# Experts' first scatter-adds ordered by constant waits, with no empty transfers ahead of them

## The diff under test

The four indirect DMAs that added zeros to unused rows in attention's fourth step, one for each of the four semaphores `sent`, are gone, and with them the wait for them ahead of send 0 and the 16 that they gave each semaphore. The value `behind` was added to a count that they kept above zero. Sends 1 to 4 now wait by a constant until the send in front has landed; from send 5 on, `behind` decides as before. The wait for `behind` itself (`ordered`) stands ahead of send 5.

```diff
-            def empty_sends():
-                pool.wait_ge(fill_ready, 1)
-                for u in range(SENDS):
-                    stand_alone(pool)
-                    pool.indirect_dma_start(
-                        out=z_d, out_offset=bass.IndirectOffsetOnAxis(ap=fill_u[:, u, X_IDX:X_IDX + 1], axis=0),
-                        in_=fill[:, u, 0:D], in_offset=None, compute_op=ALU.add).then_inc(sent[u], 16)
...
-                if at.known and at.b == 3:
-                    empty_sends()
...
         def sent_before(u, turn):
-            return turn * (RING // SENDS) + u // SENDS + 1
+            return turn * (RING // SENDS) + u // SENDS
...
             for u in range(SENDS):
-                eng.wait_ge(sent[u], 16 + 16 * len(range(u, NT, SENDS)))
+                eng.wait_ge(sent[u], 16 * len(range(u, NT, SENDS)))
...
                 if not (isinstance(t, int) and t < 2):
                     two = turn + (u - 2) // RING
                     pool.wait_ge(sent[(u - 2) % SENDS], sent_before((u - 2) % RING, two) * 16 + 16)
-                if not (isinstance(t, int) and t == 0):
+                if isinstance(t, int) and 0 < t <= SENDS:
+                    pool.wait_ge(sent[t - 1], 16)
+                elif not (isinstance(t, int) and t == 0):
                     extra = pool.value_load(...)
...
             after()
-            for done in sent:
-                pool.wait_ge(done, 16)
-            pool.wait_ge(ordered, 1)
             pool.wait_ge(sum_begun[0], 16 * BEGUN)
             pool.wait_ge(sum_begun[1], 16 * (NG - BEGUN))
             for t in range(LATE):
+                if t == SENDS + 1:
+                    pool.wait_ge(ordered, 1)
                 send(t, t % RING, t // RING)
                 late(t)
```

More of the change, by code:

```diff
@@ L672, in build @@
         xr_u = xr[:].bitcast(U32)
-        fill_u = fill[:].bitcast(U32)
         lg = sb("lg", [P, GB, E])
```

## The computation

```python
x = x + tanh(g_xattn) * attention(layernorm(x), ctx, ctx, mask)    # x: 32 x 128 x 128
h = layernorm(x)
probs = softmax(h @ gate_w)                     # 8 experts
w, idx = top_k(probs, 2); w = w / w.sum(-1)
for i in range(8):
    wi = where(idx == i, w, 0).sum(-1)
    out += (silu(h @ w1[i]) * (h @ w3[i])) @ w2[i] * wi     # 128 -> 512 -> 128
x = x + tanh(g_ffn) * out
```

## Where the time went without the edit

| | |
|---|---|
| median of 3 runs | 455.29 us (454.5 to 456.39) |
| profiled execution, its own time | 454.01 us |
| its span | 452.3 us |
| mean granted TensorE clock | 0.975 |
| PE busy | 403.5 us (89%) |
| DVE busy | 297.0 us (66%) |
| ACT busy | 238.4 us (53%) |
| POOL (GpSimd) busy | 263.7 us (58%) |
| sends, L1848 | 71, 1637 ns each |
| scatters, L1379 | 64, 1016 ns each |

### One profiled run, no edit

How to read it: one execution, slowest core, us unless ns; L and a number is a source line. 1 busy time by engine, 2 the same in 40 slices (tenths; PEclk the granted TensorE clock), 3 DMA queues, 4 the chain that set the end, 5 groups by cost and what they waited for, 6 DMA issues and landing times.

```text
span 452.3 us, 14359 instructions
## 1 busy us (share of the span) xinstructions
PE 403.5 (89%) x4547; PEld 359.5 (79%) x4548; DVE 297.0 (66%) x801; ACT 238.4 (53%) x564; POOL 263.7 (58%) x318
## 2 busy tenths in 40 slices
PE   2979979999899999998888999999999999999950
PEld 1666758878777778776678999999999999999940
DVE  4966797798788788889658568755545455454410
ACT  3758506657676677757575444444444444444420
POOL 5844544753746546373746878865566566666660
PEclk9989979999999999999999999999999999999995
DMA  7964447655756666678222433333543343433325
GB/s 214 285 126 88 99 90 179 110 107 121 167 129 167 146 128 158 119 174 230 59 66 71 67 52 56 61 55 56 71 69 48 48 57 47 58 47 42 30 23 191
DMA packets 75358, 46.49 MB, mean 103 GB/s; under 512 B 8672, under 2 KB 72066, under 8 KB 75138
## 3 DMA queue, kind: packets, MB, share of 16 engines
q1 hardware_dynamic: 59072, 34.84, 33.9%
q0 software_dynamic: 12848, 9.18, 15.7%
q10 hardware_dynamic: 3392, 1.88, 1.7%
HBM read 18.12 MB, written 14.46 MB: 72 GB/s over the span
## 4 chain that ended last, share of the span: by engine, by line
PE 72%; DVE 11%; issue 5%; ACT 4%; DMA 2%; POOL 2%; POOLq 1%; DVEq 0%; SPq 0%; ACTq 0%
PE ps_scores L1723 26%; PE ps_max_scores L1731 13%; PE ps_values L915 8%; PE ps_max_scores L871 7%; PE ps_scores L901 5%; PE ps_max_scores L855 3%; PE ps_scores L855 2%; DVE rsplit L1154 2%; POOL sums_scratch L1848 2%; PE ps_out L939 2%; DMA xs<-in_x_dram 2%; PE ps_values L1714 2%; DVE qkf L573 1%; PE ps_values L924 1%; ACT w_all L479 1%
## 5 line engine op out<-in xcount | busy, mean ns | idle before, releaser
L1848 POOL DMA_INDIRECT sums_scratch<-va,xg x71 | 116.2, 1637 | 61.6 <-issue 29.6
L1723 PE MATMUL ps_scores<-xgT,qs 128*128 128x128 f32 x1136 | 139.0, 275 | 0.6 <-issue 0.3
L1723 PEld LDWEIGHTS ps_scores<-xgT,qs 128*128 128x128 f32 x1136 | 132.5, 192 | 1.4 <-issue 0.9
L1811 DVE TENSOR_TENSOR qs<-qs,ps_scores 128x512 f32<-128x512 f32 x71 | 48.8, 687 | 74.8 <-PE ps_scores L1723 70.9
L1154 DVE TENSOR_REDUCE rsplit<-ps_max_scores 128x4 f32<-128x512 f32 x128 | 85.0, 684 | 15.8 <-PE ps_max_scores L855 13.7
L1379 POOL DMA_INDIRECT expert_rows_scratch<-xr,pos x64 | 65.0, 1016 | 27.5 <-issue 13.0
L1731 PE MATMUL ps_max_scores<-w_all,qs 128*128 x568 | 75.4, 276 | 2.2 <-DVE qs L1811 1.4
L1731 PEld LDWEIGHTS ps_max_scores<-w_all,qs 128*128 128x128 f32 x568 | 69.0, 192 | 2.9 <-issue 2.8
L1050 ACT ACTIVATE pT<-ps_scores 128x1024 f32<-128x1024 f32 x64 | 62.0, 1022 | 17.5 <-PE ps_scores L855 17.4
L1771 ACT ACTIVATE qs<-ps_scores 128x512 f32<-128x512 f32 x71 | 42.4, 597 | 33.5 <-PE ps_scores L1723 33.5
L1672 DVE COPY qs<-w_all 128x1024 f32 x71 | 51.6, 727 | 11.0 <-issue 4.7
(11 more groups left out here) (219 smaller groups left out, 536.6 us busy)
## 6 DMA issues: line engine op xcount, KB each, us to landing
qs<-w_all SPq DMA_DIRECT2D x96, 64.0 KB
ks<-w_all SPq DMA_DIRECT2D x96, 64.0 KB
w_all<-in_L_ffn_w_dram SPq DMA_DIRECT2D x24, 256.0 KB
xg<-expert_rows_scratch SPq DMA_DIRECT2D x71, 65.0 KB, 1.9
xs<-in_x_dram SPq DMA_DIRECT2D x4, 512.0 KB, 5.9
sums_scratch<-xs SPq DMA_DIRECT2D x8, 256.0 KB, 3.6
sums_scratch<-va,xg POOLq DMA_INDIRECT x71
expert_rows_scratch<-fill SPq DMA_DIRECT2D x16, 65.0 KB, 3.9
```

What stands on the lines that cost most here:

```text
L1723: ins = nc.tensor.matmul(bank[u % 2][:, c * P:(c + 1) * P], w13[:, u % 2, n, c * P:(c + 1) * P], xgT[:], start=True, stop=True)
L1811: nc.vector.tensor_tensor(hidT[:, u % 2], act_s[:, u % 2], ps_b[u % 2], ALU.mult).then_inc(hid_ready, 1)
L1848: pool.indirect_dma_start(out=z_d, out_offset=bass.IndirectOffsetOnAxis(ap=xg_u[:, u, X_IDX:X_IDX + 1], axis=0), in_=yt[:, u], in_offset=N ...
```

## Expected

The prediction took TensorE to bind the experts, with send delays reaching it at tile 33. It summed 455.3 + 3.8 (later sends) - 0.6 (removed work) = 458.5 us, took 458.2 for a possibly earlier landing, range 455.4 to 460.6.

## Timing with the edit

Change in run time: +0.81%.

| | before | after |
|---|---|---|
| median, runs of the two kernels taken together | 453.82 us (27 runs) | 457.75 us (27 runs) |
| ratio after / before, 95% interval | | 1.0081 [1.0059, 1.0103] |
| profiled execution, its own time | 454.01 us | 455.52 us |
| its span | 452.3 us | 453.8 us |
| mean granted TensorE clock | 0.975 | 0.971 |

The change costs 0.81%, about 3.7 us. The ratio is formed from the fast runs of the two kernels and is not the quotient of their medians, which would be 1.0087 here and lies up to 0.3% from the ratio in the experiments. The profiled execution of the changed kernel is one of its quick ones (its runs reach from 455.09 to 462.64 us), so the traces are read for single steps and the ratio for the size.

What follows compares the result with a forecast made beforehand.

Steps and rivals of the forecast that it cites:

- Step 1: In the experts: TensorE binds, at about 2.79 us a tile, except once, at tile 33, where it waits for GpSimd.
- Step 2: At tile 33: send 20's delay passes through load 32 and the fill stores; loads from 33 on come about 3.8 us later.
- Step 3: At sends 1 to 4: waiting for the landing in front makes four steps of 4.15 us, 16.6 for 12.8, 3.8 us more.
- The single row: Profile row of one send that waits for the landing in front: it starts 4.15 us after that send (352.60 - 348.45).
- Step 4: In attention: removing four empty sends saves 0.3 us, and removing the four waits ahead of send 0 as much; 0.6 us together.
- TensorE is not waiting for GpSimd there: In attention, 82.2 to 89.6 us: empty sends occupy GpSimd without holding TensorE, so their removal was given only 0.3 us.
- The way to the other side: At sends 1 to 4: landing within about 3.3 us, covered by the scatter, leaves only 0.6 us saved, 454.7 us; no separate chance.

## Looking back

### Why the prediction was right in its number and wrong in what it said binds

**The cause.** A send is the indirect DMA with which GpSimd adds one tile's results to the sums in DRAM; there are 71, numbered from 0. Sends 1 to 4 now each wait until the one in front has landed, which puts send 4 back by 4.2 us (it starts 17.0 us after send 0, before it was 12.8), and all later sends stand on it. The row of sends ends the kernel, so the delay ends in the time. With those four waits alone taken away the kernel took 452.17 us where the kernel before took 454.57 (ratio 0.9967); with them alone added to the kernel before it took 458.27 (1.0078); with two of the four 455.59 against 454.95 (1.0009). The whole change measured 1.0081, about 3.7 us.

What follows send 4 takes 179 to 182 us in every kernel, with and without the waits. The spread, 3 us between single executions, is nearly as large as the effect, so the table shows where the delay arises, and the size is taken from the ratios. From the traces, us:

| kernel | this execution took | send 0 starts | send 0 to 4 | send 4 to 70 | send 70 to the end |
|---|---|---|---|---|---|
| before | 454.01 | 246.8 | 12.8 | 180.2 | 12.5 |
| after | 455.52 | 245.2 | 17.0 | 179.1 | 12.6 |
| no constant waits | 451.85 | 244.6 | 12.9 | 180.5 | 12.2 |
| before, with the four waits added | 462.38 | 248.2 | 18.9 | 181.2 | 12.3 |
| two constant waits | 457.22 | 245.8 | 15.0 | 182.1 | 12.7 |
| after, fill stores early | 456.87 | 246.1 | 17.0 | 179.6 | 12.5 |
| the same, TensorE's work cut | 455.44 | 244.3 | 16.8 | 180.2 | 12.4 |
| before, fill stores early | 453.76 | 246.1 | 13.2 | 180.4 | 12.4 |

"Fill stores early": the eight stores of padding rows, which stand between the loads of tiles 32 and 33, are issued ahead of loads 29 to 32 instead.

**Step 1, that TensorE binds the experts with 2.79 us a tile: wrong.** In the changed kernel with the stores early, TensorE's work was cut by 19 us, so that its tiles came every 2.51 us for most of the way. The last result was there 13.2 us sooner, the sends still took 180.2 us from send 4 to send 70, and the time stayed (456.48 us, and 457.56 us with the whole work). The row of sends binds there: GpSimd's 1.6 us for each, and the landing of earlier ones that it must wait for. For the kernel before this is read from its trace and not from a cut: each send starts 1.85 us or more after its result was written, where 0.76 us is enough for one that starts on its result. It isn't the pace that decides, as 66 tiles of 2.79 us are 184 us and the sends need 180; in the kernel before the sends start 9 us behind their results, fall back to 14 us behind by send 14, and catch up from there without quite reaching them. The margin at the end is about 1 us, so TensorE, 89% busy, looks like the bound. The chain of waits that ends last misleads too: in the kernel with the stores early it gives TensorE's two product lines 73% of the experts' stretch, though every result there lies 6.5 us or more before its send. Perfetto Trace Analysis, a page of the Trainium skill, says under Identifying the Most-Contended Engine to find the bottleneck by occupancy, for TensorE by its throughput and by the share of its weight loads in place of its busy share. Here the weight loads stood at 79% and TensorE's own row at 89%, GpSimd's at 58%, and the cut showed that TensorE wasn't what bound in the kernel with the stores early; the measurement decides.

**Step 2, that the delay reaches TensorE through the load of tile 32, the fill stores and the loads of tiles 33 on, which come 3.8 us late, and is paid there: it happens in part, and the cost doesn't need it.** TensorE's wait for the rows of tile 33 did grow, from 0.52 to 3.21 us, and the granted clock fell behind it. The loads came 1.35 us later, not 3.8: send 0 started 1.6 us earlier, and sends 4 to 20 took 48.1 us in place of 49.6, which the prediction had ruled out. Whether that is more than chance is open, as with the waits added to the kernel before they took 49.6 again. With the fill stores moved up TensorE waited for no rows at all, and the kernel still took 457.56 us against 454.57 (1.0076). The same move in the kernel before gave 0.9996. In the changed kernel both paths arrive together, with sends 66 to 68 only 0.8 to 0.9 us behind their results, so TensorE's lateness may add to single long executions; on the whole it adds nothing that shows (1.0081 with it, 1.0076 without).

**Step 3, four steps of 4.15 us each in place of 3.2, 3.8 us more in all: right.** Measured 4.0 to 4.4 us a step, 4.2 us more in all. In time, the waits cost 3.5 us with the empty sends kept and 5.2 without them, by the ratios, each with 1.4 to 1.5 us to either side. The single row that the size rested on was a fair one. DMA: Bandwidth & Descriptors, a page of the Trainium skill, puts a transfer issued from GpSimd at about 2.0 us plus its bytes at 436 GB/s, most of the fixed part being the confirmation of the last write (section on the anatomy of such a DMA). For the 65 KB of a send that would be 2.2 us, an estimate from that page. The trace of the changed kernel has more: 3.4 us from a send's start to its landing (median of 71, 3.1 to 4.6), and another 0.8 us until the send that waits for it starts. The measurement decides.

**Step 4, 0.6 us for the removed work: not settled.** Without the waits the removal was worth 1.5 us (452.17 us, ratio 0.9967, 0.4 to 2.6 us); with the waits in both kernels it was worth nothing (1.0081 against 1.0078, with 1.7 us to either side). Both leave room for 0.6. "TensorE is not waiting for GpSimd there" held, but the traces show that the empty sends cost attention something. They held up GpSimd's next addition until 89 us, so that two additions ran one behind the other, and the second met a small VectorE operation on the way to TensorE. That operation took 1.42 us in the kernel before:

```profile
91.21 1.42 DVE L1170 TENSOR_TENSOR rsplit<-rsplit 128x16 f32<-128x16 f32 x1
```

and after the change, on a timeline 0.8 us ahead:

```profile
90.37 0.55 DVE L1169 TENSOR_TENSOR rsplit<-rsplit 128x16 f32<-128x16 f32 x1
```

The GPSIMD Engine Reference of the Trainium skill says in its specifications that GpSimd shares its SBUF interfaces with VectorE, and contends with VectorE operations of two SBUF inputs. The trace agrees: this one has two, its median over 32 is 0.18 us, and it took 1.42 us while a GpSimd copy and a GpSimd addition ran. In all three traces with empty sends attention's step there took 5.5 to 5.6 us, in all five without them 4.9 to 5.0. That makes 0.6 us, and the shorter gap ahead of send 0 (1.20 to 1.01 us) 0.2 more. No run isolates that operation.

**The way to the other side, a landing of 3.3 us that the scatter between covers: it didn't come.** The landing itself was near that, 3.4 us at the median. What the argument left out is the 0.8 us that pass between a landing and the start of the send that waits for it (landing at 438.60, start at 439.39), so even the shortest pair took 4.0 us, and the scatter covers only 3.2.

So the sum, 455.3 + 3.8 - 0.6, was met (ratio 1.0081, 3.7 us) with a delay 0.4 us too small by the traces and a saving that isn't known to better than a microsecond, and with the right delay handed to the wrong bearer. That the number held all the same is in part luck: the delay of the sends ends in the time without the path that the prediction sent it on.

### What to carry to other kernels

Take an engine's queue as a row of its own: if each of its items starts later after its input was ready than it would have to, all the way to the end, that row sets the end, however low its busy share and however full another engine looks. Here 6.5 us and more with the stores early was a clear case, 1.85 us against the 0.76 us needed a narrow one; a chain of waits that jumps to TensorE at each result can hide this. A wait added anywhere in such a row costs what nothing beside it covers, at its head too: here a step of 4.2 us instead of the 3.2 that send and scatter took anyway. Where two paths arrive together, a trace can't say which is paid; take one away and see. And the test for who binds is cheap: cut the suspect's work and see whether the time moves.

### What the runs showed of the hardware

A GpSimd send of 65 KB that adds in DRAM takes 1.6 us of GpSimd and lands 3.4 us after its start (median in the changed kernel, 3.1 to 4.6). One that waits for it starts 4.0 to 4.5 us after it, in one case 5.9 us. After 3.2 us of idling TensorE's granted clock was 0.86 on average over the 12 us around and 0.50 in two of them, where the 0.5 us wait of the kernel before left it at 1.00; eight products took 1.82 us in place of 1.06. A 128x16 VectorE operation of 0.18 us took 1.42 us beside two GpSimd operations.
